# A graph layer on one core: a written-out projection with four row buffers and the bias added on VectorE, and four row buffers in the last stage

## The diff under test

The turns of the projection are written out. There are four row buffers, three result buffers and two sets of turned rows. Gathers are issued three turns ahead and take their indices from the kept table of nodes, as the scatters do. TensorE turns the rows of the next turn ahead of the products of this one. The product with the row of ones is gone: VectorE reads the products from PSUM, adds the bias and writes the result buffer, tile by tile, and a scatter waits for its own tile. For that the biases are loaded broadcast to 128 partitions. In the last stage there are four row buffers, and gathers three turns ahead.

```diff
--- before.py
+++ after.py
@@ -153,9 +153,9 @@
         nc.scalar.dma_start(w.Wqr[:, c, :, :], Wq[:, r, :].rearrange("t p n -> p t n")).then_inc(w.s_w, 16)
         nc.scalar.dma_start(w.W[:, c, :, 0:S.PROJ], Wv[:, r, :].rearrange("t p n -> p t n")).then_inc(w.s_w, 16)
         nc.scalar.dma_start(w.W[:, c, :, KO:S.TW], Wk[:, r, :].rearrange("t p n -> p t n")).then_inc(w.s_w, 16)
-    nc.scalar.dma_start(w.bias[:, :, 0:S.PROJ], bv.unsqueeze(0)).then_inc(w.s_w, 16)
-    nc.scalar.dma_start(w.bias[:, :, KO:S.TW], bk.unsqueeze(0)).then_inc(w.s_w, 16)
-    nc.scalar.dma_start(w.bqr[:], bq.unsqueeze(0)).then_inc(w.s_w, 16)
+    nc.scalar.dma_start(w.bias[:, :, 0:S.PROJ], bc(bv, 0, P)).then_inc(w.s_w, 16)
+    nc.scalar.dma_start(w.bias[:, :, KO:S.TW], bc(bk, 0, P)).then_inc(w.s_w, 16)
+    nc.scalar.dma_start(w.bqr[:], bc(bq, 0, P)).then_inc(w.s_w, 16)
 
 
 def group_nodes(nc, k, S, ntype, slots, w, *params):
@@ -294,56 +294,99 @@
 
 def project(nc, k, S, x, w, table, joint):
 
+
     H, DK, PROJ, T, KC, B, NBT, N, IN = S.H, S.DK, S.PROJ, S.T, S.KC, S.B, S.NBT, S.N, S.IN
     TAIL = PROJ - (H - 1) * DK
     WN, QO = S.TW, S.KW
-    KO = QO + DK
+    RB = 4
+    RK = 3
     with ExitStack() as ctx:
         s = Scope(nc, ctx, "proj")
         W, Wqr, bias, bqr, s_w = w.W, w.Wqr, w.bias, w.bqr, w.s_w
-        idx = [s.sb(f"idx{h}", [P, B], I32) for h in range(2)]
-        xr = [s.sb(f"xr{h}", [P, B, IN]) for h in range(2)]
-        xT = s.sb("xT", [P, B, IN])
-        kv = [s.sb(f"kv{h}", [P, B, WN]) for h in range(2)]
-        pT = [s.pb(f"pT{n}", [P, 2, IN]) for n in range(2)]
+        xr = [s.sb(f"xr{h}", [P, B, IN]) for h in range(RB)]
+        xT = [s.sb(f"xT{h}", [P, B, IN]) for h in range(2)]
+        kv = [s.sb(f"kv{h}", [P, B, WN]) for h in range(RK)]
+        pT = [[s.pb(f"pT{h}{n}", [P, 2, IN]) for n in range(2)] for h in range(2)]
         pP = [s.pb(f"pP{n}") for n in range(B)]
-        s_wq, s_clr, s_idx, s_xT, s_xTc, s_p, s_kv, s_turn, s_dve, s_x = [
-            s.sem(n) for n in ("wq", "clr", "idx", "xT", "xTc", "p", "kv", "turn", "dve", "x")]
-        s_g = [s.sem(f"g{h}") for h in range(2)]
-        s_sc = [s.sem(f"sc{h}") for h in range(2)]
+        s_wq, s_clr, s_xT, s_xTc, s_p, s_kv, s_turn, s_dve, s_x = [
+            s.sem(n) for n in ("wq", "clr", "xT", "xTc", "p", "kv", "turn", "dve", "x")]
+        s_g = [s.sem(f"g{h}") for h in range(RB)]
+        s_sc = [s.sem(f"sc{h}") for h in range(RK)]
         block = ctx.enter_context(nc.Block())
 
         @block.sync
         def _(sp):
             sp.dma_start(joint[:, S.OUT:], x).then_inc(s_x, 16)
-            for h in range(2):
-                sp.wait_ge(s_sc[h], 16 * B * (NBT // 2))
+            for h in range(RK):
+                sp.wait_ge(s_sc[h], 16 * B * ((NBT + RK - 1 - h) // RK))
             sp.wait_ge(s_x, 16)
 
         @block.gpsimd
         def _(pool):
             last_node = nc.gpsimd.to_reg(N - 1)
 
-            def gather_x(n, h):
-                pool.wait_ge(s_idx, n + 1)
-                pool.sem_inc(s_turn, 1)
+            def gathers(n):
+                if n >= RB:
+                    pool.wait_ge(s_xT, 2 * (n - RB + 1))
+                    pool.sem_inc(s_turn, 1)
                 for j in range(B):
-                    nc.gpsimd.indirect_dma_start(xr[h][:, j, :], None, x, bass.IndirectOffsetOnAxis(idx[h][:, j:j + 1], 0),
-                                                 bounds_check=last_node, oob_is_err=False).then_inc(s_g[h], 16)
-
-            def body(n, h, turn, more):
-                if more:
-                    gather_x(n + 1, 1 - h)
-                pool.wait_ge(s_kv, n + 1)
-                pool.sem_inc(s_turn, 1)
+                    nc.gpsimd.indirect_dma_start(xr[n % RB][:, j, :], None, x,
+                                                 bass.IndirectOffsetOnAxis(k.nodes[:, n * B + j:n * B + j + 1], 0),
+                                                 bounds_check=last_node, oob_is_err=False).then_inc(s_g[n % RB], 16)
+
+            for h in range(RB):
+                nc.gpsimd.memset(xr[h][:], 0.0).then_inc(s_clr, 1)
+            pool.wait_ge(s_clr, RB)
+            pool.sem_inc(s_turn, 1)
+            for n in range(RB - 1):
+                gathers(n)
+            for n in range(NBT):
+                if n + RB - 1 < NBT:
+                    gathers(n + RB - 1)
                 for j in range(B):
-                    nc.gpsimd.indirect_dma_start(table, bass.IndirectOffsetOnAxis(idx[h][:, j:j + 1], 0), kv[h][:, j, :], None,
-                                                 bounds_check=last_node, oob_is_err=False).then_inc(s_sc[h], 16)
-            nc.gpsimd.memset(xr[1][:], 0.0)
-            nc.gpsimd.memset(xr[0][:], 0.0).then_inc(s_clr, 1)
-            pool.wait_ge(s_clr, 1)
-            gather_x(0, 0)
-            in_turns(pool, NBT, body)
+                    pool.wait_ge(s_kv, n * B + j + 1)
+                    pool.sem_inc(s_turn, 1)
+                    nc.gpsimd.indirect_dma_start(table, bass.IndirectOffsetOnAxis(k.nodes[:, n * B + j:n * B + j + 1], 0), kv[n % RK][:, j, :], None,
+                                                 bounds_check=last_node, oob_is_err=False).then_inc(s_sc[n % RK], 16)
+
+        @block.tensor
+        def _(pe):
+            def transposes(n):
+                h = n % 2
+                pe.wait_ge(s_g[n % RB], 16 * B * (n // RB + 1))
+                if n >= 2:
+                    pe.wait_ge(s_xTc, 2 * (n - 1))
+                for j in range(B):
+                    for c in range(KC):
+                        last = nc.tensor.transpose(pT[h][j // 2][:, j % 2, c * P:(c + 1) * P], xr[n % RB][:, j, c * P:(c + 1) * P], k.ident[:])
+                    if j % 2:
+                        last.then_inc(s_xT, 1)
+
+            transposes(0)
+            pe.wait_ge(s_wq, 1)
+            for n in range(NBT):
+                if n + 1 < NBT:
+                    transposes(n + 1)
+                types = tile_types(nc, k, S, nc.tensor, n)
+                for j in range(B):
+                    if j % 2 == 0:
+                        pe.wait_ge(s_xTc, 2 * n + j // 2 + 1)
+                    if n:
+                        pe.wait_ge(s_kv, (n - 1) * B + j + 1)
+                    for c in range(KC):
+                        last = nc.tensor.matmul(pP[j][:, 0:WN], xT[n % 2][:, j, c * P:(c + 1) * P],
+                                                W[:].rearrange("p c t n -> p c (t n)")[:, c, bass.ds(types[j] * WN, WN)],
+                                                start=(c == 0), stop=(c == KC - 1))
+                    last.then_inc(s_p, 1)
+
+        @block.scalar
+        def _(act):
+            for n in range(NBT):
+                for j in range(2):
+                    act.wait_ge(s_xT, 2 * n + j + 1)
+                    if n >= 2:
+                        act.wait_ge(s_p, (n - 1) * B)
+                    nc.scalar.activation(xT[n % 2][:, 2 * j:2 * j + 2, :], pT[n % 2][j][:], ACT.Copy).then_inc(s_xTc, 1)
 
         @block.vector
         def _(dve):
@@ -361,54 +404,17 @@
                 link(nc.vector.tensor_tensor(o(0, DK), q(0, DK), q(DK, 2 * DK), ALU.add))
                 link(nc.vector.tensor_tensor(o(0, DK), o(0, DK), q(2 * DK, 3 * DK), ALU.add))
                 link(nc.vector.tensor_tensor(o(0, TAIL), o(0, TAIL), q(3 * DK, PROJ), ALU.add))
-            nc.vector.memset(bias[:, :, PROJ:QO], 0.0)
-            nc.vector.memset(W[:, :, :, PROJ:QO], 0.0).then_inc(s_wq, 1)
-
-        @block.tensor
-        def _(pe):
-            pe.wait_ge(s_wq, 1)
-
-            def body(n, h, turn, more):
-                types = tile_types(nc, k, S, nc.tensor, n)
-                pe.wait_ge(s_g[h], 16 * B * (turn + 1))
-                pe.wait_ge(s_xTc, 2 * n)
+                if to is W:
+                    nc.vector.memset(W[:, :, :, PROJ:QO], 0.0).then_inc(s_wq, 1)
+            link(nc.vector.memset(bias[:, :, PROJ:QO], 0.0))
+            flat = bias[:].rearrange("p t n -> p (t n)")
+            for n in range(NBT):
+                types = tile_types(nc, k, S, nc.vector, n)
+                if n >= RK:
+                    dve.wait_ge(s_sc[n % RK], 16 * B * (n // RK))
                 for j in range(B):
-                    for c in range(KC):
-                        last = nc.tensor.transpose(pT[j // 2][:, j % 2, c * P:(c + 1) * P], xr[h][:, j, c * P:(c + 1) * P], k.ident[:])
-                    if j % 2:
-                        last.then_inc(s_xT, 1)
-                pe.wait_ge(s_kv, n)
-                for j in range(B):
-                    if j % 2 == 0:
-                        pe.wait_ge(s_xTc, 2 * n + j // 2 + 1)
-                    for c in range(KC):
-                        nc.tensor.matmul(pP[j][:, 0:WN], xT[:, j, c * P:(c + 1) * P],
-                                         W[:].rearrange("p c t n -> p c (t n)")[:, c, bass.ds(types[j] * WN, WN)],
-                                         start=(c == 0), stop=False)
```

(40 more changed lines are left out.)

## The computation

```python
def typed_linear(x, W, b, node_type):
    out = jnp.zeros((x.shape[0], W.shape[2]), x.dtype)
    for t in range(W.shape[0]):
        out = jnp.where((node_type == t)[:, None], x @ W[t] + b[t], out)
    return out
...
K = typed_linear(x, Wk, bk, node_type)      # 256 -> 192, 19 types
Q = typed_linear(x, Wq, bq, node_type)
V = typed_linear(x, Wv, bv, node_type)
...                                         # attention over the edges, in both directions
h = jnp.concatenate([agg, agg], axis=1)
o = typed_linear(h, Wa, ba, node_type)
y = o + x
mu = y.mean(axis=-1, keepdims=True)
var = y.var(axis=-1, keepdims=True)
yn = (y - mu) / jnp.sqrt(var + LN_EPS)
return yn * gamma[node_type] + beta[node_type]
...
x = _layernorm(x + layer(x, ...), axis=-1)
```

## The kernel as it stood

| | |
|---|---|
| median of 3 runs | 9991.26 us (9989.2 to 9998.15) |
| profiled execution, its own time | 9994.34 us |
| its span in the trace | 9992.6 us |
| busy: TensorE, VectorE, ScalarE, GpSimd | 6360.8, 6541.9, 4360.4, 5689.7 us |
| 116 to 573 us (projection): TensorE, GpSimd busy | 324.33, 137.44 us; granted clock 0.65 |
| 9470 to 9989 us (last stage): TensorE, VectorE busy | 208.19, 149.67 us; granted clock 0.55 |

### Profiler output for the unedited kernel

How to read it: one execution, slowest core, us unless ns; L and a number is a source line. 1 busy time by engine, 2 the same in 40 slices (tenths; PEclk the granted TensorE clock), 3 DMA queues, 4 the chain that set the end, 5 groups by cost and what they waited for, 6 DMA issues and landing times. The chain is left out here.

```text
span 9992.6 us, 137436 instructions
## 1 busy us (share of the span) xinstructions
PE 6360.8 (64%) x34016; PEld 4321.0 (43%) x34017; DVE 6541.9 (65%) x13906; ACT 4360.4 (44%) x13243; POOL 5689.7 (57%) x5436
## 2 busy tenths in 40 slices
PE   3778666666665577677767677621677643899543
PEld 1257444444443344444444444410555432677322
DVE  1068999999997566666666666652555537888523
ACT  0100433344433455555555555521555543888411
POOL 4230777777777577777777777756888800000022
PEclk6655555555555788888888888865988877999755
DMA  3110000000000788888888888876999994787510
GB/s 100 43 51 2 8 9 9 9 9 9 9 9 9 244 262 261 263 259 261 260 261 258 261 260 258 255 197 210 334 332 332 322 131 135 254 259 258 197 43 23
DMA packets 1355142, 1664.99 MB, mean 167 GB/s; under 512 B 418366, under 2 KB 1154898, under 8 KB 1354722
## 3 DMA queue, kind: packets, MB, share of 16 engines
q1 hardware_dynamic: 854746, 958.02, 29.4%
q0 software_dynamic: 260288, 671.32, 21.8%
q10 hardware_dynamic: 239946, 34.12, 3.3%
HBM read 1059.06 MB, written 641.81 MB: 170 GB/s over the span
## 5 line engine op out<-in xcount | busy, mean ns | idle before, releaser
L1118 PE MATMUL exch_pG<-exch_tab,exch_ohT 128*128 x3328 | 1528.4, 616 | 953.7 <-ACT exch_kc L1040 949.3
L1541 PE MATMUL sum_pS<-sum_row,sum_oh 128*128 128x260 f32 x6656 | 1670.8, 408 | 698.3 <-issue 292.3
L985 POOL DMA_INDIRECT exch_row<-table,exch_of x1664 | 1676.2, 1007 | 551.0 <-issue 507.9
L830 POOL DMA_INDIRECT recs<-place_rec,place_addr x1568 | 1598.5, 1019 | 509.2 <-issue 485.6
L1541 PEld LDWEIGHTS sum_pS<-sum_row,sum_oh 128*128 128x128 f32 x6656 | 1309.7, 202 | 1059.0 <-issue 856.0
L1118 PEld LDWEIGHTS exch_pG<-exch_tab,exch_ohT 128*128 128x128 f32 x3328 | 768.1, 242 | 1696.8 <-issue 1502.2
L1580 DVE TENSOR_TENSOR sum_row<-sum_row,agg_al 128x1792 f32<-128x1792 f32 x416 | 841.4, 2023 | 510.1 <-DMA sum_row<-spill 496.9
L1199 POOL DMA_INDIRECT bys<-sum_pb x768 | 949.5, 1236 | 273.6 <-issue 225.3
L1199 POOL DMA_INDIRECT bys<-exch_pb x832 | 841.2, 1011 | 312.2 <-issue 248.2
L1563 ACT ACTIVATE sum_off<-kept_ramp,sum_neg 128x128 f32<-128x128 f32 x3328 | 1017.6, 388 | 0.0
L784 DVE SCALAR_TENSOR_TENSOR place_junk<-place_pB,place_own_g,sort_tri 128x128 bf16<-128x128 f32 x3136 | 879.8, 347 | 15.3 <-issue 15.2
(11 more groups left out here) (297 smaller groups left out, 12097.1 us busy)
## 6 DMA issues: line engine op xcount, KB each, us to landing
spill<-exch_row SPq DMA_DIRECT2D x208, 1024.0 KB, 5.1
sum_row<-spill SPq DMA_DIRECT2D x208, 1024.0 KB, 7.8
sum_row<-bys SPq DMA_DIRECT2D x208, 1024.0 KB, 4.9
mid<-exch_pb SPq DMA_DIRECT2D x208, 528.0 KB
sum_pb<-mid SPq DMA_DIRECT2D x192, 528.0 KB, 4.6
exch_row<-table,exch_of POOLq DMA_INDIRECT x1664
recs<-place_rec,place_addr POOLq DMA_INDIRECT x1568
bys<-exch_pb POOLq DMA_INDIRECT x832
```

The lines of the kernel that those rows point to most:

```text
L830: nc.gpsimd.indirect_dma_start(recs, bass.IndirectOffsetOnAxis(addr[:, par, 0, t:t + 1], 0), rec[:, par, t, :], None, bounds_check=last_sl ...
L985: nc.gpsimd.indirect_dma_start(row[q][:, t, TD:TD + S.TW], None, table, bass.IndirectOffsetOnAxis(of[q][:, t:t + 1], 0), bounds_check=last ...
L1118: nc.tensor.matmul(pG[t % 3][:, 0:VK], ohT[ring(j, 2)][:, t, :], flat[:, bass.ds(tiles[t] * GW, VK)], start=True, stop=True).then_inc(s_ga ...
L1541: last = nc.tensor.matmul(pS[h * HG + t // 2][:, 0:AW], oh[h][:, t, :], row[j][:, t, :], start=(t % 2 == 0), stop=(t % 2 == 1))
```

## Measured

New time over old: 0.9456, so faster.

The kernel with the whole change takes 9450.94 us (median of 4 runs, 9428.41 to 9453.14) against 9990.23 us before: a ratio of 0.9456, 95% interval 0.9442 to 0.947, 539.3 us less. The forecast was 9530 us with a range from 9460 to 9615 us: the direction was right, the gain was larger than the range allowed, which ends 9.1 us above the measured time.

A forecast was written before the change was run, and what follows sets the result against it. The prediction took both stages to be bound by their own turns, not by a full engine. From 9991 us it took 231 (projection) and 239 (last stage), added 10 of costs: 9531, given as 9530 us, range 9460 to 9615.

The forecast's parts named there:

- 231 us from the projection: Projection: 17 turns fall from 25.6 to 12 us each, 231 us less.
- 239 us from the last stage: Last stage: 15 turns fall from 31.9 to 16.0 us with a fourth row buffer, 239 us less.
- 10 us of new costs: Both stages: three more memsets, four earlier gathers and three broadcast bias rows, mostly ahead of a wait, add 10 us.
- the ring from a finished z: Last stage: closes every turn with three row buffers; with four it has two turns, so 16.0 us a turn.
- 12.6 us a turn of its own: Last stage: TensorE's turn of 31.9 us less its 19.3 us wait for gathered rows, below the 16.0 us turn.
- 12 us a turn: Projection: turn taken between GpSimd's floor of 10.4 us and TensorE at the low clock, 16 us.
- what is dropped without a price of its own: Projection: the written-out form drops the index copy and the bias products; no separate saving was given for either.
- the index buffer that the forecast named: Projection: TensorE stands 8.07 us at a turn's head until the previous turn's scatters land and free an index buffer.
- The rival by which the time would not have fallen: Both stages: software DMA queue landings keep turns at 25.6 and 31.9 us, about 10,015 us; chances same 0.02, slower 0.01.

## Afterwards

### Why the forecast had the direction right and the gain too small

The forecast was 9530 us: 231 us from the projection, 239 us from the last stage, 10 us of new costs. The measured time is 9450.94 us, 539.3 us less than before. The main cause of the gain is that in both stages gathers now run far enough ahead that a turn no longer closes a ring of its own, and that in the projection TensorE also lost its bias product. With the projection changed alone the kernel took 9696.04 us (292.0 us less), with the last stage changed alone 9750.42 us (237.6 us less). A ring here is the chain of steps from the moment a buffer is free to the moment when the work that it feeds sets free the next one.

- **The last stage: right, to 2 us.** The forecast said that the ring from a finished z through four scatters, four gathers, the landing, turning, products and VectorE, back to the next z, closes every turn with three row buffers and every second turn with four, so that a turn of 31.9 us becomes one of 16.0 us. Measured: in the middle of the stage two turns take 34.0 us, and fifteen turns take 237.8 us, 15.86 each; 240.5 us less where 239 were forecast. The ring is the same as before, where ten of fifteen turns took 34.0 us and the others about 28. One number in it was too small: the forecast gave TensorE 12.6 us a turn of its own, an average over both clocks, and at the low clock it is 14.2 us. In 34.0 us TensorE waits only 5.5 us, once in two turns. So the ring still sets the turn, but TensorE at the low clock is close behind, and a fifth row buffer, which was not tried, could by this estimate give at most 17.0 - 14.2 = 2.8 us a turn there.
- **The projection: right mechanism, the turn mis-sized.** The forecast took 12 us a turn, between what GpSimd's eight issues need, 10.4 us, and TensorE's 16 us at the low clock, for all 17 turns. This is the step that failed. Measured: 9.57 us on average, 435.7 us down to 162.7, which is 273.0 us and not 231. Two things were wrong in it. First, TensorE had less to do than that: its turn takes about 7.6 us at the high clock (6.54 us of products, 1.09 of turning), in the stretch from 131 to 278 us the granted clock was 0.94 although it waited up to 3 us for rows in a turn, and the turns that ran partly at the low clock took it about 9.3 us (1.09 us of turning and 8.21 of products in one). So GpSimd's issues alone set the turn, 10.45 us. Second, the last three turns have no gathers left to issue; they take 5.1 us each. That gives 14 x 10.5 + 3 x 5.1 = 162 us. Each of the two is worth about 21 us: 14 x 1.5 and 3 x 6.9.
- **Taking the bias product off TensorE counts.** The forecast listed it among what is dropped without a price of its own. With the product kept on TensorE and VectorE only copying, the kernel took 9510.44 us, 59.5 us more; its projection was 44.2 us longer, a turn took 11.89 us, and TensorE was busy in all of the 199 us looked at. With the product gone TensorE needs less than GpSimd.
- **Running ahead counts more.** With only two row buffers in the projection and all the rest of the change the kernel took 9600.10 us, 149.2 us more, with 19.5 us in a turn whose rows show TensorE standing 9.70 us for gathered rows. The projection took 352.4 us in it, 475.6 before and 201.0 with the whole change. So the index buffer that the forecast named as the wait at the head of a turn was not the only thing in the way: with it gone, the depth of the gathers still costs 151.4 us. The 123.2 us that the rest of the change gives without that depth are the index buffer, the second set of turned rows, the third result buffer and the bias together; no run separates them.
- **New costs of 10 us: wrong.** The stages begin sooner, not later. The first scatters of the projection start 2.2 us earlier than before (130.34 and not 132.57 us), though the three biases now bring 1824 KB each. In the last stage they come 46.2 us after its first memset where it was 52.4 us: TensorE's second tile there ran at the high clock, 1.13 us for its products where it was 2.08. Behind the last scatters of the projection 10.4 us pass where it was 9.0 us. In all some 7 us less, a miss of 17 us.
- **The untouched stages: about 19 us that no term held.** The turns and the edges of the two stages give 273.0 + 240.5 + 7.1 = 520.6 of the 539.3 us; the 19 us are what is left. In the two traces themselves the untouched stretch between the stages took 8860.0 us before and 8813.6 after, 46.4 us less, but the execution traced after the change was the quickest of four, 22.5 us below the median. The placement of the edges took 2202.5 us in the trace before and 2176.6 us after, by the same operations. It took 2178.1 us with the projection alone, 2180.3 us with two row buffers, 2188.4 us with the bias product kept and 2194.3 us with the last stage alone. The short ones all have the changed projection with the bias on VectorE, but there is one trace of each kernel, and the kernel with the projection alone does not decide it: it saved 292.0 us with an interval of 271 to 303 us, which holds the 274.3 us that its stage gives. Whether this goes with the change or is chance stays open, and no cause for it was tried.

Together: 9531 - 42 (the projection's turns) - 1.5 (the last stage) - 17 (start and end of the stages) - 19 (untouched stages) = 9451.5 us. The first and largest of these is the term that was mis-sized; the last is a remainder and explains nothing. The rival by which the time would not have fallen, that landings on GpSimd's queue keep both turns at 25.6 and 31.9 us, is refuted: the turns took 9.57 and 15.86 us, GpSimd issues in the projection without waiting for a landing, and the median gather lands 2.7 us after its issue. The time that the forecast gave for this rival, 10,015 us, does not follow from its own term either: 9991 + 10 is 10,001 us.

The page "DMA: Bandwidth & Descriptors" of the Trainium skill says, under "Anatomy of one DMA — SWDGE (gpsimd) path", that such a transfer costs about 2.0 us plus its bytes over 436,000 per us. For the 128 KB of one gather that would be an estimate of 2.3 us, and the trace's 2.7 us is near it. The same page says under "SWDGE vs HWDGE vs iDMA" that GpSimd itself computes these descriptors, in software. The trace agrees, with 1.0 us of GpSimd's time and 0.3 us between two for nearly every gather and scatter, back to back over whole turns.

### What to carry to other kernels

Write down the ring that a turn closes, buffer by buffer, and count how many turns it spans: its length divided by that count is the turn, as long as no engine needs more. Two turns in a ring of 34 us made 17.0 us a turn here, and 15.9 us on average with the pairs that ran partly at the high clock (29.5 us for the first). Once the ring is out of the way, size each engine's own turn, TensorE's at both clocks (7.6 us at the high clock in the projection here, 14.2 us at the low one in the last stage), and treat the first and last turns apart: those that issue only scatters took half as long.

### What the runs showed of the hardware that was not expected

- A wait in each turn need not cost TensorE its clock. With waits of 0.7 to 3.0 us in turns of 10.5 us the granted clock was 0.93 (163 to 278 us; it was 1.00 from 131 to 163 us, where TensorE did not wait); with two row buffers, and so waits of about 9.7 us in turns of 19.5 us, it was 0.74, and the turning at the head of the turn ran at the low clock (1.97 us against 1.09). The page "TensorE: Matmul & The Clock Gate" of the Trainium skill says, in Part 1, that the array runs at 1.2 GHz when idle and is released to 2.4 GHz by activity, which agrees with these rows. The shorter waits were not wholly free, as these rows of the changed kernel show, where the turning takes anything between 1.09 and 1.97 us:

```profile
237.26 1.85 PE L361 MATMUL proj_pT<-kept_ident,proj_xr 128*128 128x128 f32 x8 [2.92 <-DMA proj_xr<-in_x,kept_nodes]
...
247.06 1.09 PE L361 MATMUL proj_pT<-kept_ident,proj_xr 128*128 128x128 f32 x8 [0.69 <-DMA proj_xr<-in_x,kept_nodes]
...
278.45 1.97 PE L361 MATMUL proj_pT<-kept_ident,proj_xr 128*128 128x128 f32 x8 [3.03 <-DMA proj_xr<-in_x,kept_nodes]
```

- An indirect transfer of 128 rows occupies GpSimd for 1.0 us and 0.3 us to the next, whether a row has 1024 bytes (gathers of x), 1888 (scatters to the table) or 2048 (gathers of the joint rows).
- The ring of the last stage does not spread its two turns evenly: they come 14.2 and 19.8 us apart and stay so for several pairs, with the sum at 34.0 us. The 14.2 us are TensorE's own turn at the low clock; the other turn has that and the 5.5 us wait for rows.
- Adding the bias on the way out of PSUM costs VectorE no more than copying: a tile took 0.65 us with the add and 0.65 us in the kernel that only copies, as this row shows:

```profile
201.20 0.65 DVE L416 COPY proj_kv<-proj_pP 128x472 f32<-128x472 f32 x1 [3.01 <-PE proj_pP L380]
```
